# Two graph-attention layers on one core: the later weight loads made timetable steps, and the first and last turns put in a new order

## The chip, the cores and the metric

The kernel runs on one core of a Trainium2 chip. The metric is the device time of one execution in microseconds; the time before is the median of three runs. Five engines work side by side, each through its own list of instructions in order: TensorE (matrix products and transposes, PE in the rows), VectorE (DVE), ScalarE (ACT), GpSimd (POOL) and SyncE (SP), which here only issues transfers. They wait for each other by semaphores.

## What is computed

128 graphs of 128 nodes with 256 features go through two layers. Cut to what matters:

```python
# layer A (x: [128, 128, 256], adj: [128, 128, 128], 8 heads of 32)
q, k, v = x @ Wq.T + bq, x @ Wk.T + bk, x @ Wv.T + bv
pros = softmax(where(adj == 0, -16384.0, q_h @ k_h.T))
z = v_h
for _ in range(4):                       # four hops
    z = 0.9 * (pros @ z) + 0.1 * v_h
x = layernorm(x + z) * gamma + beta
# layer B
nx = layernorm(x) * ln1_g + ln1_b
q, k, v = nx @ wq + bq, nx @ wk + bk, nx @ wv + bv
attn = softmax(q_h @ k_h.T / sqrt(32) + where(adj > 0, 0.1 * adj * adj, -inf))
x1 = x + (attn @ v_h) @ wo + bo
out = x1 + gelu((layernorm(x1) * ln2_g + ln2_b) @ w1 + b1) @ w2 + b2
```

## The kernel before

The graphs are taken in 64 pairs (GB = 2 graphs, 256 rows). Every matrix is held as a high part and a low part of reduced precision, and a product is three products (high by high, low by high, high by low), so one projection of a pair is 12 matrix products of 128x256 (`by_parts`, L377).

All work is cut into named steps, one for each pair: in layer A `lt`, `la`, `lx` load (turned x, adjacency, x), `xs` splits x, `qA kA vA` project, `sA` makes scores, `msA` the mask, `mA..` subtract the mask and take maxima, `eA..` exponentials, `rA wA` normalise, `pA..` turn the probabilities, `z0`..`z3` are the hops, `h0`..`h3` turn a hop's result back. `y i n` are the three norms' parts, `g` scales and shifts, `tB` turns the input of layer B. Layer B has the same names with B, then `pv` (attend), `o` (output), `tC` (turn the normed result), `u0`..`u3` and `c0`..`c3` (up and its low part), `d0 d1` (down), `st` (store). A number behind the point is the pair. Steps without pairs set up: `Wq Wk Wv Wo Wu. Wd.` split layer B's weights into parts (high on ScalarE, low on VectorE, for `Wd.` on GpSimd), `Wf` folds the first norms' shifts into biases with 26 small products on TensorE (L388, L391).

The order is one list (`Timetable.steps`): in the middle each turn runs `ORDER`, steps of six pairs interleaved; the first nine turns are the list `HEAD`, the last eight the list `TAIL`, in which numbers count from the end (`.1` is pair 63). Each engine runs its share of that one list in order (`run`), so a step that waits holds all later steps of its engine. Products go to four PSUM banks in turn (`ring`), so the order of the list also says which eviction frees which bank.

Ahead of the list, SyncE issues the weights of layer A and then, in a fixed order, every other weight, column and row (L308 to L329), with the adjacency of layer B (`adj_B`) and the second pair's x only behind them. `Wf` on VectorE and `g` on GpSimd wait for the semaphore `rest` of the eight columns and rows. The raw weights of layer B lie in tiles that the steps use later: wq, wk, wv, wo in the probabilities of layer B, w1 in `probsT_B`, w2 in `x1b`, `nx`, `n2`, `x2`.

Of the kernel before, what the change touches and what calls it, by code (L numbers as in the profile page):

```python
# [13 lines left out]
P = 128  # L14
# [41 lines left out]
wA1.2 n1.0 z2.1 xv.2 b1.0 i0.1 wA0.2 qA.3 laA.1 h2.1 tB.0 g.1 z3.1 pA10.2 pA11.2 h3.1 rA0.2 y0.1 n0.1 mB00.0 kB.0 xs.4
lt.3 mB01.0 qB.0 kA.3 sB.0 mB10.0 pA00.2 pA01.2 mB11.0 eB00.0 y1.1 vA.3 i1.1 eB10.0 rB1.0 lx.1 eB11.0 vB.0 z0.2 n1.1
eB01.0 laA.2 wB1.0 rB0.0 sA.3 kA.4 h0.2 pB10.0 mA00.3 tB.1 pB11.0 z1.2 pB00.0 mA01.3 pB01.0 eA00.3 h1.2 eA01.3 kB.1
mA10.3 rA0.3 mA11.3 wB0.0 xv.3 pv.0 laA.3 eb.1 wA0.3 z2.2 qB.1 h2.2 msB.1 eA10.3 o.0 pA00.3 y2.0 eA11.3 mB00.1 mB01.1
rA1.3 sB.1 i2.0 laB.1 mB10.1 b1.1 n2.0 z3.2 wA1.3 msA.4 mB11.1 eB00.1 qA.4 vA.4 h3.2 eB10.1 tC.0 eB01.1 laA.4 pA01.3  # L60
# [125 lines left out]
def build(nc, x, xT, adj, WqT, bq, WkT, bk, WvT, bv, gamma, beta, ln1_g, ln1_b, ln2_g, ln2_b,  # L186
# [10 lines left out]
    with ExitStack() as ctx:  # L197
# [108 lines left out]
        def _(sp):  # L306
# [14 lines left out]
            for n, w in (("q", wq), ("k", wk), ("v", wv)):  # L321
                weight(rawB[n], w, "B")
# [608 lines left out]
```

## Time and profile before

| | us |
|---|---|
| median of 3 runs | 2314.32 (2314.19 to 2317.76) |
| the profiled execution | 2317.23 |
| its span in the trace | 2315.4 |
| TensorE busy | 2266.6 |
| ScalarE busy | 1926.8 |
| VectorE busy | 1749.9 |
| GpSimd busy | 1520.4 |

The rows come from the profiled execution; times are from its span's start. Matrix products overlap, so their durations add up to more than the time that they take. A row of the order of time has start, duration, engine, line of the kernel, operation and tiles (out <- in), the number of like instructions and, in brackets, the idle time before it with what ended it. The rows leave the digits of names out: `w_high<-probsT_B` is the split of w1, `h_col` is h1_col or h2_col.

### The profile page before, as it was taken

The page shows a single profiled execution, that of the slowest core. Times are in us where ns is not written, and L with a number is a line of the kernel's source. Part 1 is how long each engine was busy: PE and PEld are TensorE (multiplying, and loading weights), DVE is VectorE, ACT ScalarE, POOL GpSimd, SP SyncE. Part 2 cuts the span into 40 slices and gives each one's busy share as a digit, 9 for nine tenths or more (in the row PEclk, how much of TensorE's full clock was granted, in tenths as well). Part 3 has the DMA queues.
Part 4 walks back from the last instruction along what each step waited for, and adds up shares of the span by engine and source line. Part 5 has one row for each costly group of instructions (what it writes and reads, how often), then busy time and mean ns, then how long its engine had stood idle before and what let it go on. Part 6 is the DMA issues. An engine that isn't in the chain of part 4 may idle for free. (4 is left out here: it accounts for less than half of the span.)

```text
span 2315.4 us, 78263 instructions
## 1 busy us (share of the span) xinstructions
PE 2266.6 (98%) x29492; PEld 2154.3 (93%) x29492; DVE 1749.9 (76%) x6993; ACT 1926.8 (83%) x6478; POOL 1520.4 (66%) x1613
## 2 busy tenths in 40 slices
PE   5999999999999999999999999999999999999997
PEld 5899999999999999999999999999999999999987
DVE  3888777787787787787787787787787787778883
ACT  5788888898898898898898898898888888888874
POOL 4766666676666666667666666666666667676551
PEclk8999999999999999999999999999999999999998
DMA  4110101101101101101101101101101101101000
GB/s 124 32 29 22 39 25 34 38 25 34 39 25 34 38 23 36 38 20 39 39 20 38 38 20 39 38 21 38 39 20 39 38 20 38 38 21 43 16 15 15
DMA packets 95781, 76.88 MB, mean 33 GB/s; under 512 B 9648, under 2 KB 95152, under 8 KB 95408
## 3 DMA queue, kind: packets, MB, share of 16 engines
q1 hardware_dynamic: 94176, 71.73, 10.0%
q8 instruction: 239, 3.92, 0.7%
q14 instruction: 134, 1.10, 0.2%
q10 hardware_dynamic: 1232, 0.14, 0.0%
HBM read 55.06 MB, written 16.78 MB: 31 GB/s over the span
## 5 line engine op out<-in xcount | busy, mean ns | idle before, releaser
L580 ACT ACTIVATE probs<-probs,negmax 128x128 f32<-128x128 f32 x2048 | 797.0, 398 | 28.1 <-DVE negmax L704 22.0
L862 POOL TENSOR_TENSOR probs<-probs,rinv 128x512 f32<-128x512 f32 x512 | 534.3, 1064 | 138.7 <-DVE rinv L718 138.4
L580 ACT ACTIVATION_READ_ACCUMULATOR probs<-probs,negmax 128x1 f32 x2048 | 402.3, 196 | 0.0
L601 ACT ACTIVATE zT<-ring_ps 128x512 f32<-128x512 f32 x256 | 157.8, 617 | 182.4 <-PE ring_ps L459 182.2
L377 PE MATMUL ring_ps<-inT_C_high,w_high 128*128 128x256 f32 x1024 | 302.4, 295 | 5.3 <-DVE inT_C_low L675 4.0
L515 PE MATMUL ring_ps<-w_high,hT_high 128*128 128x256 f32 x1024 | 296.8, 290 | 1.0 <-DVE hT_low L790 1.0
L451 PE MATMUL ring_ps<-ident,probs 128*128 128x128 f32 x2048 | 293.3, 276 | 3.1 <-ACT hT_high L621 1.6
L515 PE MATMUL ring_ps<-w_low,hT_high 128*128 128x256 f32 x1024 | 286.5, 280 | 0.0
L515 PE MATMUL ring_ps<-w_high,hT_low 128*128 128x256 f32 x1024 | 286.2, 279 | 0.0
L377 PE MATMUL ring_ps<-inT_C_high,w_low 128*128 128x256 f32 x1024 | 285.8, 279 | 0.0
L377 PE MATMUL ring_ps<-inT_C_low,w_high 128*128 128x256 f32 x1024 | 285.8, 279 | 0.0
L790 DVE TENSOR_TENSOR hT_low<-hidden,hT_high 128x512 fp32r<-128x512 f32 x256 | 231.4, 905 | 62.5 <-ACT hT_high L621 56.2
L451 PEld LDWEIGHTS ring_ps<-ident,probs 128*128 128x128 f32 x2048 | 227.4, 141 | 29.5 <-issue 26.9
L704 DVE CUSTOM_DVE_ANT_0 probs<-score_ps,mask_B 128x128 f32<-128x128 f32 x1024 | 228.4, 283 | 29.2 <-PE score_ps L442 29.2
L868 POOL TENSOR_TENSOR rstd<-moments,eps 128x2 f32<-128x2 f32 x192 | 39.4, 205 | 313.3 <-DVE moments L773 312.9
L704 DVE CUSTOM_DVE_ANT_0 probs<-score_ps,mask_A 128x128 f32<-128x128 f32 x1024 | 229.5, 283 | 4.3 <-PE score_ps L442 3.1
L621 ACT ACTIVATE hidden<-ring_ps,b_col 128x256 f32<-128x256 f32 x512 | 218.8, 490 | 13.9 <-PE ring_ps L377 9.9
L621 ACT ACTIVATE hT_high<-ring_ps,b_col 128x256 fp32r<-128x256 f32 x512 | 220.9, 503 | 0.0
L459 PE MATMUL ring_ps<-probsT_A,z 128*32 128x128 f32 x6144 | 209.2, 277 | 1.2 <-DVE z L738 1.0
L757 DVE TENSOR_TENSOR x<-ring_ps,x1b 128x512 f32<-128x512 f32 x64 | 44.2, 690 | 209.9 <-PE ring_ps L377 203.6
L377 PEld LDWEIGHTS ring_ps<-inT_C_high,w_high 128*128 128x128 f32 x1024 | 194.7, 190 | 7.9 <-DVE inT_C_low L675 4.8
L377 PEld LDWEIGHTS ring_ps<-inT_C_low,w_high 128*128 128x128 f32 x1024 | 195.2, 191 | 0.0
(150 smaller groups left out, 7378.3 us busy)
## 6 DMA issues: line engine op xcount, KB each, us to landing
xT_sb<-in_xT_dram SPq DMA_DIRECT2D x64, 256.0 KB, 3.1
x_sb<-in_x_dram SPq DMA_DIRECT2D x64, 256.0 KB, 2.8
out_dram<-x SPq DMA_DIRECT2D x128, 128.0 KB, 1.9
adj_A<-in_adj_dram SPq DMA_DIRECT2D x64, 128.0 KB, 3.1
adj_B<-in_adj_dram SPq DMA_DIRECT2D x64, 128.0 KB, 2.3
probsT_B<-in_L_gnn_w_dram SPq DMA_DIRECT2D x1, 1024.0 KB, 7.8
qT_B<-in_L_gnn_Wq_dram SPq DMA_DIRECT2D x1, 256.0 KB, 3.6
kT_B<-in_L_gnn_Wk_dram SPq DMA_DIRECT2D x1, 256.0 KB, 4.8
```

Source lines behind the costliest of these rows:

```text
L377: mm = pe.matmul(dst, left(a, kc), right(b, kc), start=(n == 0), stop=(n == len(pairs) - 1))
L451: mm = pe.transpose(ring(name, g)[:, r * P:(r + 1) * P], probs[:, UNIT[l, b], half * HR + r, :], ident[:, :])
L459: mm = pe.matmul(ring(name, g)[r * HD:(r + 1) * HD, (b * C + c) * P:(b * C + c + 1) * P], src[:, b, h * HD:(h + 1) * HD], prT[:, b, h, :], ...
L515: mm = pe.matmul(ring(name, g)[:, 0:H], hT[a][:, f, b * P:(b + 1) * P], w2_p[c][:, f, :], start=(n == 0), stop=(n == len(pairs) - 1))
L580: e = act.activation(probs[:, u, h, :], probs[:, u, h, :], ACT.Exp, bias=negmax[:, u, h:h + 1], scale=-1.0, accum_out=sums[:, u, h:h + 1])
L601: act.activation(zT[k][:, :, :, :], ring(name, g).rearrange("p (b c n) -> p b c n", b=GB, c=C), ACT.Copy).then_inc(s_out[name], 1)
L621: e = act.activation(dst[:, i, :], ring(name, g)[:, i * T:(i + 1) * T], ACT.Gelu, bias=b1_col[:, 2 * f + i:2 * f + i + 1])
L704: t = dve.tensor_tensor_reduce(probs[:, u, h, :], score_ps[:, r, (b * C + half) * P:(b * C + half + 1) * P], mask[l][:, b, :], -1.0, HIGHE ...
L757: dve.tensor_tensor(x2[:, :, :], ring(name, g).rearrange("p (b n) -> p b n", b=GB), x1b[:, :, :], ALU.add).then_inc(s_out[name], 1)
L790: dve.tensor_tensor(hT[1][:, 2 * f:2 * f + 2, :], hidden[:, f % 2, :, :], hT[0][:, 2 * f:2 * f + 2, :], ALU.subtract).then_inc(s_h_low, 1)
L862: pool.tensor_tensor(probs[:, u, hs, :], probs[:, u, hs, :], rinv[:, u, hs].unsqueeze(2).to_broadcast([P, HR, P]), ALU.mult).then_inc(s_pr ...
L868: pool.tensor_tensor(rstd[n][:, :, :], moments[n][:, :, 1:2], eps[:, :].unsqueeze(1).to_broadcast([P, GB, 1]), ALU.add).then_inc(s_shifted ...
```

## The change

Two things are edited. First, the loads behind layer A's weights become six steps of the list: `Lo` (wo), `LB` (wq, wk, wv), `Lu` (w1 and its two columns), `Lc` (three columns and the row bvB), `Ld` (w2), `Lr` (four rows), each put somewhere among the loads of the first pairs; `laA.0` and `lx.0`, which had been issued ahead of the list, are steps too, and the turned x of pair 0 is issued first of all. The semaphore `rest` becomes `columns` (for `Wf`) and `rows` (for `g`). Second, `HEAD` and `TAIL` are written in a new order; `ORDER` and both numbers of turns stay.

```diff
 HEAD = """
-eb.0 qA.0 lx.0 laB.0 xs.0 laA.0 kA.0 eA00.0 vA.0 mA00.0 sA.0 msA.0 eA01.0 xs.1 mA01.0 lt.0 qA.1 lt.1 mA10.0 mA11.0
...
+Lo.0 xs.0 Wo.0 Wq.0 Wv.0 Wk.0 msA.0 qA.0 LB.0 eb.0 xs.1 laA.0 laB.0 kA.0 mA00.0 Wu1.0 vA.0 eA00.0 eA01.0 msB.0 mA01.0
...
-SET_UP = {"Wf": ("fold",), "Wo": ("split_o",)}
+SET_UP = {"LB": ("load_proj",), "Lu": ("load_up",), "Lo": ("load_wo",), "Ld": ("load_down",), "Lc": ("load_columns",),
+          "Lr": ("load_rows",), "Wf": ("fold",), "Wo": ("split_o",)}
...
-            weight(rawA["q"][:, :, :], WqT, "Aq")
             sp.dma_start(xT_sb[:, :, :], xT_v[0]).then_inc(s_xT, 16)
-            weight(rawA["k"][:, :, :], WkT, "Ak")
-            weight(rawA["v"][:, :, :], WvT, "Av")
-            sp.dma_start(adj_sb["A"][:, :, :], adj_v[0]).then_inc(s_adj["A"], 16)
-            for n, w in (("q", wq), ("k", wk), ("v", wv)):
-                weight(rawB[n], w, "B")
-            weight(w1_raw, w1, "up")
-            column(h2_col, ln2_b, "up")
-            column(g2_col, ln2_g, "up")
-            sp.dma_start(x_sb[:, :, :], x_v[0]).then_inc(s_x, 16)
-            weight(rawB["o"], wo, "o")
-            for f, t in enumerate(w2_raw):
...
+            for n, w in (("q", WqT), ("k", WkT), ("v", WvT)):
+                weight(rawA[n][:, :, :], w, "A" + n)
+
+            def load_proj(name, g):
+                for n, w in (("q", wq), ("k", wk), ("v", wv)):
+                    weight(rawB[n], w, "B")
+
+            def load_up(name, g):
+                weight(w1_raw, w1, "up")
+                column(h2_col, ln2_b, "up")
+                column(g2_col, ln2_g, "up")
...
+            def load_columns(name, g):
+                for t, w in ((colB["q"], lbq), (colB["k"], lbk), (b1_col, b1)):
+                    column(t, w, "columns")
+                row(bvB_row, lbv, "columns")
+
+            def load_rows(name, g):
+                for t, w in ((gamma_row, gamma), (beta_row, beta), (bo_row, bo), (b2_row, b2)):
+                    row(t, w, "rows")
...
-                if g or l == "B":
-                    sp.dma_start(adj_sb[l][:, :, :], adj_v[g]).then_inc(s_adj[l], 16)
+                sp.dma_start(adj_sb[l][:, :, :], adj_v[g]).then_inc(s_adj[l], 16)
...
-                dve.wait_ge(s_in["rest"], 16 * 8)
+                dve.wait_ge(s_in["columns"], 16 * 4)
...
-                    pool.wait_ge(s_in["rest"], 16 * 8)
+                    pool.wait_ge(s_in["rows"], 16 * 4)
```

SyncE's transfers, from wo or from the last rows of the constants to the second pair's turned x. Before, adj_B stands behind all constants:

```order
L314 DMA bvB_row<-in_L1_gnn_bv_dram 128x256
L314 DMA gamma_row<-in_L0_gnn_gamma_dram 128x256
L314 DMA beta_row<-in_L0_gnn_beta_dram 128x256
L314 DMA bo_row<-in_L1_gnn_bo_dram 128x256
L314 DMA b2_row<-in_L1_gnn_b2_dram 128x256
L344 DMA adj_B<-in_adj_dram 128x2x128
L338 DMA xT_sb<-in_xT_dram 128x2x256 x2
```

And now, with `probs` the raw wo, wq, wk, wv and `probsT_B` the raw w1:

```order
L310 DMA probs<-in_L1_gnn_wo_dram 128x2x256
L310 DMA probs<-in_L1_gnn_wq_dram 128x2x256
L310 DMA probs<-in_L1_gnn_wk_dram 128x2x256
L310 DMA probs<-in_L1_gnn_wv_dram 128x2x256
L356 DMA adj_A<-in_adj_dram 128x2x128
L356 DMA adj_B<-in_adj_dram 128x2x128
L310 DMA probsT_B<-in_L1_gnn_w1_dram 128x2x1024
L313 DMA h2_col<-in_L1_gnn_ln2_b_dram 128x2x1
L313 DMA g2_col<-in_L1_gnn_ln2_g_dram 128x2x1
L351 DMA xT_sb<-in_xT_dram 128x2x256
```

Both adjacencies and the turned x of pair 1 have moved ahead of the columns, the rows and w2.

ScalarE from the split of layer A's weight v to pair 0's exponentials, before:

```order
L530 ACTIVATE wA_v_high<-v_B 128x512
L572 ACTIVATE qT_A<-ring_ps,colA_q 128x256 x2
L572 ACTIVATE kT_A<-ring_ps,colA_k 128x256 x2
L580 ACTIVATE probs,sums<-probs,negmax 128x128 x8
L572 ACTIVATE qT_A<-ring_ps,colA_q 128x256 x2
```

And now:

```order
L543 ACTIVATE wA_v_high<-v_B 128x512
L553 ACTIVATE wo_high<-probs 128x512
L548 ACTIVATE wB_q_high<-probs,g1_col 128x256 x2
L548 ACTIVATE wB_v_high<-probs,g1_col 128x256 x2
L548 ACTIVATE wB_k_high<-probs,g1_col 128x256 x2
L585 ACTIVATE qT_A<-ring_ps,colA_q 128x256 x2
L585 ACTIVATE kT_A<-ring_ps,colA_k 128x256 x2
L557 ACTIVATE w1_high<-probsT_B,g2_col 128x1024
L593 ACTIVATE probs,sums<-probs,negmax 128x128 x16
```

Four splits stand ahead of the evictions of pair 0's q and k, a fifth ahead of its exponentials. On TensorE `Wf` (now L401 and L404) stands right behind the scores of pair 0 and ahead of pair 1's projections; before it stood between hops of pairs 0 and 1.

TensorE near the end, from the output product of pair 61 to the values of pair 62 (`zT`, `z`: the last pair's hops; `n2`: the normed result, turned by `tC`), before:

```order
L377 MATMUL ring_ps<-wo_high,oT_low 128x256
L459 MATMUL ring_ps<-probsT_A1,z1 32x128 x16
L479 MATMUL ring_ps<-ident,zT2 128x128 x4
L451 MATMUL ring_ps<-ident,probs 128x128 x4
L459 MATMUL ring_ps<-probsT_A1,z2 32x128 x16
L451 MATMUL ring_ps<-ident,probs 128x128 x4
L479 MATMUL ring_ps<-ident,zT3 128x128 x4
L402 MATMUL ring_ps<-ident,n2 128x128 x4
L377 MATMUL ring_ps<-wB_v_high,inT_B_high 128x256
```

And now:

```order
L390 MATMUL ring_ps<-wo_high,oT_low 128x256
L455 MATMUL score_ps<-kT_B,qT_B 128x128 x16
L415 MATMUL ring_ps<-ident,n2 128x128 x4
L390 MATMUL ring_ps<-wB_v_high,inT_B_high 128x256
L390 MATMUL ring_ps<-wB_v_low,inT_B_high 128x256
```

The last pair's hops and the turned probabilities no longer stand between the output product and the turn; the scores of pair 62 do.

## Rows read from the trace of the kernel before

**Rows 1.** Stretches: us, busy of PE, PEld, DVE, ACT, POOL; clock; DMA share; GB/s.

```profile
0.00:40.00 40.00, 19.97 (x160) 18.75 (x160) 10.44 (x57) 15.33 (x55) 15.12 (x23) 0.83 0.56 167
40.00:80.00 40.00, 35.67 (x448) 31.05 (x448) 28.24 (x91) 27.10 (x87) 27.87 (x28) 0.83 0.13 36
80.00:240.00 160.00, 157.01 (x2054) 146.27 (x2053) 133.82 (x516) 136.92 (x471) 107.70 (x113) 1.00 0.09 25
1000.00:1900.00 900.00, 900.00 (x11858) 859.87 (x11857) 689.70 (x2814) 771.64 (x2610) 609.06 (x647) 1.00 0.11 33
2200.00:2250.00 50.00, 46.12 (x544) 42.71 (x542) 40.80 (x131) 37.41 (x118) 29.60 (x33) 1.00 0.05 16
2250.00:2290.00 40.00, 32.51 (x319) 30.28 (x318) 21.88 (x69) 22.73 (x68) 13.00 (x14) 0.91 0.04 11
```

**Rows 2.** Order of time, TensorE: scores of pairs 0 and 1.

```profile
14.68 1.17 PE L442 MATMUL score_ps<-kT_A,qT_A 32*128 32x128 f32 x32
27.83 0.58 PE L377 MATMUL ring_ps<-inT_A_high,wA_q_high 128*128 128x256 f32 x1 [11.97 <-POOL inT_A_low L843]
...
35.03 1.17 PE L442 MATMUL score_ps<-kT_A,qT_A 32*128 32x128 f32 x32
```

**Rows 3.** Order of time, VectorE, at the first maximum.

```profile
25.07 0.42 DVE L670 SCALAR_TENSOR_TENSOR edges<-adj_B 128x256 f32<-128x256 int32 x1 [15.69 <-DMA adj_B<-in_adj_dram]
...
26.01 0.28 DVE L704 CUSTOM_DVE_ANT_0 probs<-score_ps,mask_A 128x128 f32<-128x128 f32 x1
```

**Rows 4.** Order of time, SyncE's queue: issue times of wv, w1 and adj_B.

```profile
4.49 0.77 SPq L308 DMA_DIRECT2D probs<-in_L_gnn_wv_dram  x1
5.31 0.84 SPq L308 DMA_DIRECT2D probsT_B<-in_L_gnn_w_dram  x1
...
19.58 0.43 SPq L344 DMA_DIRECT2D adj_B<-in_adj_dram  x1
```

**Rows 5.** Order of time, TensorE: hops, Wf's first row, the turn of pair 0.

```profile
42.15 1.08 PE L459 MATMUL ring_ps<-probsT_A,v_A 128*32 128x128 f32 x32
...
55.02 2.00 PE L459 MATMUL ring_ps<-probsT_A,z 128*32 128x128 f32 x32
...
61.79 1.84 PE L388 MATMUL ring_ps<-h_col,probs 128*128 128x1 f32 x16
...
71.20 1.94 PE L459 MATMUL ring_ps<-probsT_A,z 128*32 128x128 f32 x32
...
75.86 0.60 PE L402 MATMUL ring_ps<-ident,nx 128*128 128x128 f32 x4
```

**Rows 6.** A stretch as in rows 1, during and after Wf.

```profile
66.00:74.00 8.00, 8.00 (x56) 6.69 (x57) 6.26 (x22) 3.14 (x12) 4.34 (x6) 0.50 0.30 83
```

**Rows 7.** DMA issues: transfer, queue, count, KB, us from issue to landing.

```profile
probsT_B<-in_L_gnn_w_dram SPq DMA_DIRECT2D x1, 1024.0 KB, 7.8
...
probs<-in_L_gnn_wv_dram SPq DMA_DIRECT2D x1, 256.0 KB, 7.0
```

**Rows 8.** Order of time: splits of layer B's weights on ScalarE and on VectorE.

```profile
48.51 0.90 ACT L535 ACTIVATE wB_q_high<-probs,g_col 128x256 fp32r<-128x256 f32 x2
...
49.44 2.75 DVE L653 SCALAR_TENSOR_TENSOR wB_q_low<-probs,g_col,wB_q_high 128x256 fp32r<-128x256 f32 x2 [0.22 <-ACT wB_q_high L535]
...
51.71 1.14 ACT L544 ACTIVATE w_high<-probsT_B,g_col 128x1024 fp32r<-128x1024 f32 x1
...
60.36 0.85 DVE L653 SCALAR_TENSOR_TENSOR wB_k_low<-probs,g_col,wB_k_high 128x256 fp32r<-128x256 f32 x2
```

**Rows 9.** The page's costliest groups: busy us, mean ns, idle before; exponentials, hop copies.

```profile
L580 ACT ACTIVATE probs<-probs,negmax 128x128 f32<-128x128 f32 x2048 | 797.0, 398 | 28.1 <-DVE negmax L704 22.0
...
L601 ACT ACTIVATE zT<-ring_ps 128x512 f32<-128x512 f32 x256 | 157.8, 617 | 182.4 <-PE ring_ps L459 182.2
```

**Rows 10.** Order of time, pair 62 near the end: result's eviction, then its turn on TensorE.

```profile
2263.96 0.69 DVE L757 TENSOR_TENSOR x<-ring_ps,x1b 128x512 f32<-128x512 f32 x1 [3.67 <-PE ring_ps L377]
...
2269.34 0.78 PE L402 MATMUL ring_ps<-ident,n 128*128 128x128 f32 x4 [2.71 <-DVE n L784]
```

More of the change, by code:

```diff
@@ L56 @@
[L56 to L60, printed above, removed]
@@ L78 @@
+mA10.7 n1.5 eA01.7 d0.3 z2.6 pv.4 tB.5 mA11.7 rA0.7 eA10.7 wA0.6 eA11.7 i2.3 d1.3 rA1.7 laB.5 kB.5 st.2 qB.5 o.4 lx.6
+sB.5 wB0.4 i0.5 wB1.4 y2.4 pA10.7 mB00.5 pA00.7 g.5 mB01.5 eB00.5 msB.5 pA11.7 pA01.7 h2.6 n2.4 i1.5 qA.8 mB10.5
+eB01.5 laB.6 kA.8 b2.3 lt.8 z3.6 st.3 rB0.5 mB11.5 xv.6
 """
@@ L101 @@
[L101 to L104 removed]
+tC.8 xs.4 h3.6 wA0.5 z0.5 laA.4 lx.5 y0.6 vB.7 wA1.5 eB10.7 eB11.7 xv.5 n0.6 u0.8 msA.4 u1.8 rB1.7 h0.5 c0.8 i2.8
@@ L105 @@
+mB01.1 mB10.1 n2.2 mB11.1 eB01.1 rB0.1 tC.2 g.1 vB.1 eB10.1 eB11.1 rB1.1 u0.2 b2.3 c0.2 c1.2 u1.2 i1.1 pB10.1 pB00.1
+u2.2 pB01.1 u3.2 pB11.1 c2.2 c3.2 wB1.2 pv.1 d0.2 wB0.2 d1.2 o.1 y2.1 st.2 n2.1 msB.1 tC.1 i2.2 u0.1 b1.1 wB0.1 b2.2
+c0.1 c1.1 u1.1 wB1.1 c2.1 i2.1 u2.1 c3.1 u3.1 d0.1 b2.1 st.1 d1.1
 """
@@ L266, in build @@
         s_const0, s_const = sem("s_const0"), sem("s_const")
-        s_in = {n: sem(f"s_in_{n}") for n in ("Aq", "Ak", "Av", "colA", "bvA", "B", "o", "up", "down", "rest")}
+        s_in = {n: sem(f"s_in_{n}") for n in ("Aq", "Ak", "Av", "colA", "bvA", "B", "o", "up", "down", "columns", "rows")}
         s_whighA, s_whigh, s_wA = sem("s_whighA"), sem("s_whigh"), sem("s_wA")
@@ L314, in row, with load_wo, load_down @@
                 sp.dma_start(t[:, :], w.partition_broadcast(P)).then_inc(s_in[signal], 16)
-            weight(rawA["q"][:, :, :], WqT, "Aq")
             sp.dma_start(xT_sb[:, :, :], xT_v[0]).then_inc(s_xT, 16)
-            weight(rawA["k"][:, :, :], WkT, "Ak")
-            weight(rawA["v"][:, :, :], WvT, "Av")
-            sp.dma_start(adj_sb["A"][:, :, :], adj_v[0]).then_inc(s_adj["A"], 16)
-            for n, w in (("q", wq), ("k", wk), ("v", wv)):
-                weight(rawB[n], w, "B")
-            weight(w1_raw, w1, "up")
-            column(h2_col, ln2_b, "up")
-            column(g2_col, ln2_g, "up")
-            sp.dma_start(x_sb[:, :, :], x_v[0]).then_inc(s_x, 16)
-            weight(rawB["o"], wo, "o")
-            for f, t in enumerate(w2_raw):
-                sp.dma_start(t[:, :, :], w2.rearrange("(c p) n -> p c n", p=P)[:, 2 * f:2 * f + 2, :]).then_inc(s_in["down"], 16)
-            for t, w in ((colB["q"], lbq), (colB["k"], lbk), (b1_col, b1)):
-                column(t, w, "rest")
-            for t, w in ((bvB_row, lbv), (gamma_row, gamma), (beta_row, beta), (bo_row, bo), (b2_row, b2)):
-                row(t, w, "rest")
+            for n, w in (("q", WqT), ("k", WkT), ("v", WvT)):
[7 more added lines that the diff above has]
+                column(g2_col, ln2_g, "up")
+            def load_wo(name, g):
+                weight(rawB["o"], wo, "o")
+            def load_down(name, g):
+                for f, t in enumerate(w2_raw):
+                    sp.dma_start(t[:, :, :], w2.rearrange("(c p) n -> p c n", p=P)[:, 2 * f:2 * f + 2, :])\
+                        .then_inc(s_in["down"], 16)
+            def load_columns(name, g):
[5 more added lines that the diff above has]
+                    row(t, w, "rows")
             def load_turned(name, g):
@@ L348, in load_x @@
                     sp.wait_ge(s_xv, g)
-                    sp.dma_start(x_sb[:, :, :], x_v[g]).then_inc(s_x, 16)
+                sp.dma_start(x_sb[:, :, :], x_v[g]).then_inc(s_x, 16)
             def store(name, g):
@@ L354, in store @@
                     sp.dma_start(out_v[g][:, b, :], x2[:, b, :]).then_inc(s_stored, 16)
-            run({"load_turned": load_turned, "load_adj": load_adj, "load_x": load_x, "store": store})
+            run({"load_proj": load_proj, "load_up": load_up, "load_wo": load_wo, "load_down": load_down,
+                 "load_columns": load_columns, "load_rows": load_rows, "load_turned": load_turned, "load_adj": load_adj, "load_x": load_x, "store": store})
             sp.wait_ge(s_stored, 16 * GB * G)
```

88 lines of the change are left out of this document (43 added, 45 removed).

## The prediction

> **What bounds the kernel now.** I read the busy time stage by stage first. In the middle TensorE is busy 900.00 of 900.00 us, ScalarE 771.64 [rows 1]: TensorE is the bound there, and its order there (ORDER) is not edited. So time can only be had where TensorE stands still or runs at half its clock. It lacks 20.0 us of the first 40, 4.3 of the next 40, 3.0 from 80 to 240, 3.9 from 2200 to 2250 and 7.5 from 2250 to 2290 [rows 1]; the rest is the first load and the last pair's final chain, of which the order of the steps is the same after the edit.
>
> Then the order of time at the start. TensorE runs the scores of pair 0 at 14.68 and its next product at 27.83, an idle 11.97 us put down to inT_A_low [rows 2]. VectorE sat 15.69 us on edges, for adj_B, and the first maximum ran at 26.01 [rows 3]. The order of loads explains both: adj_B is issued at 19.58, behind 25 other loads [rows 4], and the next xT behind that. Later the constants' folding (step Wf, 26 small products) takes TensorE from 61.79 to 71.20, with the next hop behind it [rows 5]; from 66 to 74 the granted clock was 0.50 [rows 6], that is 1.2 GHz.
>
> **The change, part by part.** The changed program holds the same arithmetic; loads and steps trade places.
>
> *Loads.* adj_A and adj_B of pair 0 now come behind wv, ahead of w1; x of pair 0, w2, the columns and the rows come later. What wv needs ahead of it grows by 128 KB (wo for adj_A), what w1 needs by 384 KB (both adjacencies and wo, less adj_A's old place). wv was issued at 4.49 and landed 7.0 later, w1 at 5.31 and 7.8 later [rows 4, 7], so 1024 KB cost 13.1 - 11.5 = 1.6 us: wv lands at 11.7, w1 at 13.7. The xT of pair 1 stands right behind w1 and its two columns instead of behind w2 and all rows.
>
> *The splits of the second layer's weights.* ScalarE now does Wo, Wq, Wv, Wk ahead of the eviction of pair 0's q and k. A split of two halves took 0.90 [rows 8]: three of them from 11.7 end at 14.4, two evictions of the same shape (0.9 each) at 16.2. The scores of pair 0 move from 14.68 to 16.2: 1.5 us later, a loss. VectorE has the same splits ahead of its maxima. Beside GpSimd's work one took 2.75 us, later one 0.85 [rows 8]. At 0.85 they end with ScalarE's and cost nothing; at 2.75 three end at 20.7, 3.3 us after the scores. I take 0.85, since GpSimd then has a mask and the pair 1 halves of x and nothing else, and keep 3.3 for the range; most of that is hidden, as pair 0's probabilities are wanted on TensorE at 34 only.
>
> The Trainium skill, SBUF — State Buffer, section "SBUF: two separate sides", says that VectorE and GpSimd share a port pair under an exclusive lock, so that one waits for the other's whole instruction. The two durations of the same split agree with that; by it each of the three could wait once, which is the 2.75 above.
>
> *The first maxima and Wf.* Scores end at 17.4 (1.17 long, [rows 2]), and the maxima follow at 17.4 instead of 26.01: 8.6 us earlier. Wf stands behind the scores in TensorE's list and has its operands by then. I give it its old 71.20 - 61.79 = 9.4 us [rows 5]: 17.4 to 26.8, in a stretch where TensorE stood still. That is the main gain: 9.4 us leave a stretch in which hops and projections queued behind them. Meanwhile ScalarE and VectorE do pair 0's exponentials (16 of 398 ns, [rows 9]) and one 128x1024 split (1.14 on ScalarE, [rows 8]), done near 26.
>
> *To the first hop.* Behind Wf stand the 36 products of q, v, k of pair 1. They took 27.83 to 35.03, 7.2 us, mostly at 1.2 GHz [rows 2], 0.20 each: now 26.8 to 34.0. From 35.03 to the first hop at 42.15 [rows 2, 5] were 7.1 us: the scores, four turns of probabilities and 24 products that the new list puts later; those at half of 0.20 to all of it are 2.4 to 4.8, I take 2.6 (the clock was up by then). First hop: 34.0 + 4.5 = 38.5, before 42.15.
>
> *To the turn of the second layer's input (tB of pair 0, before at 75.86 [rows 5]).* TensorE has 21 us of work in between (7 hops of 1.08, 5 projections of 12 products at 0.10, scores of 1.17, 11 turns of at most 0.60 [rows 2, 5]); ScalarE decides. Its list from the first hop's copy to that turn holds 14 activations of 128x512 (hop copies, turned probabilities, four splits of w2) at 617 ns, 32 exponentials at 398 ns [rows 9], four pairs of projection evictions at 0.9 and a split of 1.14 [rows 8]: 8.6 + 12.7 + 3.6 + 1.1 = 26.0 us. The hop's product ends at 39.6 (1.08, [rows 5]), so the turn, which doesn't wait for the last copy, counts from 39.6 + 26.0 - 0.6 = 65. It has been passed by k of pair 3 and the last hop of pair 1, 1.3 + 1.1 = 2.4 us more work done than before. Lead: 75.9 - 65 + 2.4 = 13.3 us. ScalarE will not run 26 us without a wait: it lacked 12.9 of the 40 us from 40 to 80 [rows 1], most of it while Wf or a slow clock held TensorE. I take 2 us: lead **11**. All four compute engines have done the same share by then, so from there to the middle the lead stays; the 3.0 us still idle from 80 to 240 are the most that can be added, and as much can be lost. Bounds: 5 (ScalarE waits 8 us) to 17 (3.0 more, no waits, Wf 3 us shorter at the full clock).
>
> *Later loads at nothing.* w2 waits in SP's queue behind the mask of pair 1, near 27, and is split after 44; the rows behind pair 2's x, near 40, wanted at about 56. SP's queue holds the next xT behind both; if that cover goes, each us of late loading is a us of that stage.
>
> *The tail.* The loss to be had is 3.9 + 7.5 us idle [rows 1] and, at a mean clock of 0.91 over 40 us, some 3 us of slow products: 14. The new list brings the last pair's first layer earlier, so that it no longer fills waits. Between the output product of pair 61 and the turn of its normed result now stands only pair 62's scores. The same chain at pair 62 took 2263.96 to 2269.34 [rows 10], 5.4 us; less the scores' 1.2 that is 4.2 idle, then about 1.6 before the first up-product; once more 4.2 at pair 62, and 2 while ScalarE sets the pace of the up-products: 12.0 to 13. Gain: 1 us, bounds -4 (both waits bring the clock down, 2 us each) and +4 (the idle of the steps before them vanishes).
>
> **Sum.** 11 + 1 = 12 us off the profiled execution's 2317.23 (span 2315.4 and 1.8 around it): 2305.2. That execution lies 2.9 above the median 2314.32, so the median forecast is 2302.3, some 0.5%. About 0.2%, 4.6 us, is what a measurement of this kernel can tell from no change.
>
> **The rivals.**
> 1. *ScalarE takes the lead back.* From 80 to 240 it is busy 136.92 of 160 us [rows 1]; if the new order makes TensorE wait for exponentials there as it waits for weights now, 4 to 9 of the 11 us go. Against: ScalarE's own list is ahead by as much. Gain 3 to 8: 2306 to 2311, taken at 2309. 10%.
> 2. *The tail idles more.* The two thin places at pairs 61 and 62 cost 4 more than reckoned: gain 8, 2306. 7%.
> 3. *The early gap isn't filled:* w1 or the two columns land no earlier than adj_B did (25), and Wf starts there, 8 us late; 2310. Against: w1 landed at 13.1. 3%.
> 4. *Slower: TensorE stays at 1.2 GHz.* From 17 to 65 the new list is 1-column products, then hops with gaps between them. In before a hop of 1.08 took 2.00 at 55.02 [rows 5], and the clock fell in Wf although TensorE was busy [rows 6]. If it stays down from 34 to 65, 21 us of products double; gaps of 6 us (27 less 21) take up some of it, so 15 us are lost and the result is 3 slower, 2317; it decides from 12 us of extra slow products. Against: at 42.15, between waits too, the hop took 1.08. 4%.
> 5. *Better:* Wf at the full clock and few waits of ScalarE: gain 17 to 22, 2295. 8%.
>
> The Trainium skill, TensorE: Matmul & The Clock Gate, section "What's actually happening" of part 1, takes the half clock for the default, which activity releases. By it the hops between gaps are where rival 4 would come from; the trace has both outcomes, slow at 55.02 and full at 42.15.
>
> **How the numbers follow.** The forecast case (gain 8 to 17) has 68%. The range leaves out rival 4, half of rival 5 and the worst of 1 and 3, some 12% in all: 2294 to 2310, gains of 20 to 4. Faster by over 0.2% are the forecast, 5, 2, and six of the ten of rival 1: 0.89. Within 0.2%: the rest of 1, rival 3 and a little of 4: 0.08. Slower: 0.03.
>
> **What would show it.** Right: first maximum near 17 to 21, Wf between 17 and 28, first hop before 40, the turn of pair 0's second layer before 68, the 80 to 240 stretch no emptier than by 6 us, and the last 100 us within 4 us of before. Wrong: pair 0's scores after 20 (splits or loads late), the turn after 72 (ScalarE waits), a granted clock of 0.5 over more than 12 us from 34 to 65, or idle over 4.2 us ahead of the turns of pairs 61 and 62.

## The result, and the profile after

| | before | after |
|---|---|---|
| median of 5 runs each, same chip, us | 2314.66 (2314.19 to 2317.76) | 2305.67 (2303.54 to 2309.67) |
| the profiled execution, its span | 2317.23, 2315.4 | 2309.67, 2307.9 |

The ratio is 0.996, 95% interval 0.9945 to 0.9974: 9.0 us, some 0.4%, faster. The forecast was 12 us and 2302.3; the measured time lies 3.4 us above it and within the range.

Stretches of the changed kernel (columns as in [rows 1]); from 80 us on TensorE is as full as before:

```profile
0.00:40.00 40.00, 30.76 (x236) 29.48 (x236) 15.29 (x68) 18.29 (x55) 18.86 (x27) 0.79 0.56 160
40.00:80.00 40.00, 35.06 (x493) 30.68 (x494) 27.96 (x127) 30.32 (x110) 28.17 (x29) 0.91 0.11 34
80.00:240.00 160.00, 157.19 (x2085) 146.81 (x2084) 129.43 (x502) 136.26 (x468) 113.74 (x118) 1.00 0.11 33
```

TensorE is busy 30.76 of the first 40 us instead of 19.97. SyncE's queue shows why: adj_B is issued at 6.02 and no longer at 19.58 [rows 4], the turned x of pair 1 at 8.83.

```profile
6.02 0.67 SPq L356 DMA_DIRECT2D adj_B<-in_adj_dram  x1
6.74 0.58 SPq L310 DMA_DIRECT2D probsT_B<-in_L_gnn_w_dram  x1
...
8.83 1.05 SPq L351 DMA_DIRECT2D xT_sb<-in_xT_dram  x1
```

ScalarE and VectorE of the changed kernel, in order of time; these answer [rows 3]. ScalarE waits 2.06 us for wv, splits, evicts, and later stands still for 6.47 us because pair 1's projections are behind Wf. VectorE's 15.69 us wait for adj_B is gone:

```profile
11.88 0.91 ACT L548 ACTIVATE wB_q_high<-probs,g_col 128x256 fp32r<-128x256 f32 x2 [2.06 <-DMA probs<-in_L_gnn_wv_dram]
...
32.70 0.84 ACT L585 ACTIVATE qT_A<-ring_ps,colA_q 128x256 f32<-128x256 f32 x2 [6.47 <-PE ring_ps L390]
```

```profile
12.83 0.88 DVE L666 SCALAR_TENSOR_TENSOR wB_q_low<-probs,g_col,wB_q_high 128x256 fp32r<-128x256 f32 x2 [2.27 <-ACT wB_q_high L548]
...
15.22 0.42 DVE L683 SCALAR_TENSOR_TENSOR edges<-adj_B 128x256 f32<-128x256 int32 x1
17.90 0.29 DVE L717 CUSTOM_DVE_ANT_0 probs<-score_ps,mask_A 128x128 f32<-128x128 f32 x1 [2.27 <-PE score_ps L455]
```

TensorE of the changed kernel, against [rows 2, 5]: scores of pair 0, the three rows of Wf, the first hop, the turn of pair 0's second layer.

```profile
15.98 1.88 PE L455 MATMUL score_ps<-kT_A,qT_A 32*128 32x128 f32 x32 [1.84 <-ACT kT_A L585]
17.79 3.57 PE L401 MATMUL ring_ps<-h_col,probs 128*128 128x1 f32 x16
21.22 6.96 PE L401 MATMUL ring_ps<-h_col,probsT_B 128*128 128x1 f32 x32
28.05 2.05 PE L404 MATMUL ring_ps<-probs,h_col 128*128 128x256 f32 x4
...
38.59 1.08 PE L472 MATMUL ring_ps<-probsT_A,v_A 128*32 128x128 f32 x32
...
66.98 1.11 PE L415 MATMUL ring_ps<-ident,nx 128*128 128x128 f32 x4
```

Wf takes from 17.79 to 30.10, 12.3 us, all of it at the lower clock. The stretches of 5 us (clock in the third column from the end) show it, and a second fall at the turn of pair 0, behind waits:

```profile
15.00:20.00 5.00, 4.02 (x43) 3.83 (x43) 2.73 (x12) 3.11 (x10) 3.24 (x4) 0.63 0.49 85
20.00:25.00 5.00, 5.00 (x25) 5.00 (x25) 3.36 (x27) 4.01 (x23) 2.15 (x3) 0.50 0.34 109
25.00:30.00 5.00, 5.00 (x20) 4.64 (x21) 0.00 (x0) 1.23 (x7) 1.58 (x2) 0.50 0.42 121
30.00:35.00 5.00, 5.00 (x32) 5.00 (x31) 1.44 (x7) 0.84 (x2) 3.76 (x4) 0.67 0.39 117
60.00:65.00 5.00, 2.40 (x42) 1.57 (x40) 3.16 (x15) 4.82 (x21) 4.76 (x6) 0.90 0.00 0
65.00:70.00 5.00, 4.88 (x46) 4.38 (x47) 3.59 (x8) 4.33 (x13) 4.92 (x5) 0.50 0.02 5
```

In the middle the order is the same in both, so the same pair's output eviction on VectorE gives the lead that the head has won. Before, then after:

```profile
1015.28 0.69 DVE L757 TENSOR_TENSOR x<-ring_ps,x1b 128x512 f32<-128x512 f32 x1 [3.83 <-PE ring_ps L377]
```

```profile
1005.60 0.69 DVE L770 TENSOR_TENSOR x<-ring_ps,x1b 128x512 f32<-128x512 f32 x1 [3.83 <-PE ring_ps L390]
```

The lead is 9.7 us. The spans differ by 2315.4 - 2307.9 = 7.5, so 2.2 of the 9.7 are gone by the end. The last 100 us of each, before and then after:

```profile
2215.40:2315.40 100.00, 81.53 (x812) 75.95 (x810) 55.18 (x153) 54.73 (x157) 33.62 (x35) 0.91 0.04 13
```

```profile
2207.90:2307.90 100.00, 79.96 (x771) 75.80 (x769) 53.64 (x157) 52.72 (x154) 35.00 (x38) 0.90 0.05 16
```

TensorE is 1.6 us less busy there, at about the same clock. Its two longest waits ahead of the last chain stand at the turns of pairs 61 and 62:

```profile
2233.47 1.12 PE L415 MATMUL ring_ps<-ident,n 128*128 128x128 f32 x4 [5.00 <-DVE n L797]
...
2262.48 1.12 PE L415 MATMUL ring_ps<-ident,n 128*128 128x128 f32 x4 [4.62 <-DVE n L797]
```

Before, the turn of pair 61 did not wait, and that of pair 62 waited 2.71 [rows 10], with another 2.60 ahead of the up-product behind it:

```profile
2241.91 0.60 PE L402 MATMUL ring_ps<-ident,n 128*128 128x128 f32 x4
```

### The profile page after: what moved, and what is told of

It reads as the page before. It is cut to its first block and busy times, and to the rows that moved or that the text cites. A ratio compares the mean times of both kernels' runs of the same rounds, so it can differ in the third digit from the quotient of the medians.

```text
span 2307.9 us, 78264 instructions
## 1 busy us (share of the span) xinstructions
PE 2267.6 (98%) x29492; PEld 2157.3 (93%) x29492; DVE 1745.3 (76%) x6993; ACT 1925.3 (83%) x6478; POOL 1526.8 (66%) x1613
## 3 DMA queue, kind: packets, MB, share of 16 engines
q1 hardware_dynamic: 94176, 71.73, 10.1%
## 5 line engine op out<-in xcount | busy, mean ns | idle before, releaser
L593 ACT ACTIVATE probs<-probs,negmax 128x128 f32<-128x128 f32 x2048 | 796.0, 396 | 19.6 <-DVE negmax L717 13.6
```

The source lines that it names most:

```text
L593: e = act.activation(probs[:, u, h, :], probs[:, u, h, :], ACT.Exp, bias=negmax[:, u, h:h + 1], scale=-1.0, accum_out=sums[:, u, h:h + 1])
```

## The experiments

There are eleven runs in three groups, each group on one chip with the kernel before beside it. Gains below are against the before of their own group (medians 2316.80, 2316.65, 2315.03; four runs, four, three).

| kernel | us | gain | ratio, interval |
|---|---|---|---|
| new head, old tail | 2305.08 | 11.7 | 0.9954 [0.9942, 0.9967] |
| old head, new tail | 2318.62 | -1.8 | 1.0009 [1.0, 1.0018] |
| loads as steps alone | 2312.97 | 3.8 | 0.9986 [0.9977, 0.9995] |
| after, Wf late | 2308.29 | 8.5 | 0.9968 [0.9955, 0.998] |
| loads alone, w2 earlier | 2309.35 | 7.3 | 0.9967 [0.9954, 0.9979] |
| new head, old tail, Wf behind pair 1's projections | 2305.17 | 11.5 | 0.9948 [0.9934, 0.9961] |
| new head, old tail, splits late | 2303.02 | 13.6 | 0.9941 [0.9928, 0.9953] |
| new head, old tail, most of Wf left out | 2299.90 | 16.8 | 0.9928 [0.9916, 0.994] |
| after, again | 2305.64 | 9.4 | 0.9958 [0.9945, 0.997] |
| splits late, again | 2302.43 | 12.6 | 0.9948 [0.9934, 0.9962] |
| splits late, columns first | 2301.83 | 13.2 | 0.9944 [0.9931, 0.9956] |

### Head and tail apart

The changed kernel with the old `TAIL` (the diff), and the kernel before with the new one (the same turned round):

```diff
 TAIL = """
-tC.8 xs.4 h3.6 wA0.5 z0.5 laA.4 lx.5 y0.6 vB.7 wA1.5 eB10.7 eB11.7 xv.5 n0.6 u0.8 msA.4 u1.8 rB1.7 h0.5 c0.8 i2.8
...
+laA.4 lt.3 h3.6 xs.4 wA0.5 tC.8 y0.6 eB10.7 z0.5 wA1.5 vA.4 eB11.7 eb.6 vB.7 h0.5 u0.8 sA.4 mA00.4 n0.6 z1.5 pB00.7
...
```

> The changed program with the old TAIL: only the loads and the first nine turns are new. Theory T (the head gives all, the new tail costs): the changed program's middle stands 9.7 us earlier than before's and its last 300 us are some 2 us longer, so this run should be 9 to 11 us faster than before and about 2 us faster than the changed program. Rival U (the two tails are worth the same, the 2 us are chance of the clock): within 1 us of the changed program.

> The kernel before with the new TAIL only. Theory T: 1 to 4 us slower than before, idle of 4 to 5 us ahead of the turns of pairs 61 and 62 with a fall of the clock behind at least one. Rival U: within 1 us of before. Rival V (my forecast's term): 1 us faster.

The head gives 11.7, the tail takes 1.8 (interval 0 to 4.2). Their sum, 9.9, is close to the 9.0 and 9.4 of the whole. The eviction in the middle (1015.28 before) parts the two more finely: from it to the end of the span are 1299.9 to 1300.9 us in the nine profiles with the old tail, and 1301.1 to 1302.3 in the four with the new one. The means differ by 1.4. The old head with the new tail also has the two waits, and the clock behind them was 0.50 (2240 to 2246) and 0.55 to 0.59 (2270 to 2274):

```profile
2240.61 1.11 PE L402 MATMUL ring_ps<-ident,n 128*128 128x128 f32 x4 [5.01 <-DVE n L784]
...
2269.89 0.86 PE L402 MATMUL ring_ps<-ident,n 128*128 128x128 f32 x4 [4.62 <-DVE n L784]
```

So the gain is the head's, and the new tail costs 1 to 2 us (theory T).

### The loads alone, and w2 in their order

The old head with the load steps put in, otherwise unchanged; then the same with `Ld` (w2) ahead of two adjacencies. The same steps are taken out where the old list had them further on.

```diff
 HEAD = """
+Lo.0 LB.0 laA.0 laB.0 lt.0 Lu.0 lt.1 Lc.0 laA.1 lt.2 lx.0 laB.1 laA.2 Ld.0 lx.1 lt.3 lx.2 Lr.0 laA.3
-eb.0 qA.0 lx.0 laB.0 xs.0 laA.0 kA.0 eA00.0 vA.0 mA00.0 sA.0 msA.0 eA01.0 xs.1 mA01.0 lt.0 qA.1 lt.1 mA10.0 mA11.0
+eb.0 qA.0 xs.0 kA.0 eA00.0 vA.0 mA00.0 sA.0 msA.0 eA01.0 xs.1 mA01.0 qA.1 mA10.0 mA11.0
...
```

```diff
-Lo.0 LB.0 laA.0 laB.0 lt.0 Lu.0 lt.1 Lc.0 laA.1 lt.2 lx.0 laB.1 laA.2 Ld.0 lx.1 lt.3 lx.2 Lr.0 laA.3
+Lo.0 LB.0 laA.0 laB.0 lt.0 Lu.0 lt.1 Lc.0 laA.1 lt.2 lx.0 Ld.0 laB.1 laA.2 lx.1 lt.3 lx.2 Lr.0 laA.3
```

> The new order of loads with the old order of all other steps in HEAD, and the old TAIL: Wf stays late, weight splits stay late. Theory A (the gain is the removed wait for the loads; Wf's new place only fills what that leaves): pair 1's projections start near 18 us instead of 27.8, and the run gains 6 to 10 us, nearly as much as the whole new head. Theory B (the gain is Wf moved out of the way of the hops): the first gap shrinks but hops and Wf queue as before, gain 0 to 3 us.

> Loads as steps and the old order of everything else, as in the loads-only run, but with w2 issued ahead of the adjacency of layer B and the third pair's adjacency instead of behind them. In the loads-only run the first hop came at 32.80 and then ScalarE waited 6.33 us for w2, with TensorE idle 7.72. Theory L (the loads alone open the gap, and only that wait hid it): the wait goes, the hop's turn comes near 34.5, and the time is 7 to 10 us below the kernel before, within 2 us of the new list with its fold left late. Theory O (the new order of the steps is needed, above all the splits ahead of the first scores): the time stays 2 to 5 us below the kernel before, because ScalarE's and VectorE's splits still stand between the hops.

The first of the two gave 3.8, between theory A's 6 to 10 and theory B's 0 to 3, and less than its early rows promised. TensorE in order of time: the first hop is at 32.80, before 42.15 [rows 5], and then the turn of its result waits.

```profile
32.80 1.08 PE L473 MATMUL ring_ps<-probsT_A,v_A 128*32 128x128 f32 x32
41.60 1.11 PE L493 MATMUL ring_ps<-ident,zT 128*128 128x128 f32 x4 [7.72 <-ACT zT L615]
```

ScalarE in the same run has a split of w2 ahead of that hop's copy, and w2, issued behind loads that wait for their tiles to come free, isn't there:

```profile
39.70 0.63 ACT L562 ACTIVATE w_high<-n 128x512 fp32r<-128x512 f32 x1 [6.33 <-DMA x<-in_L_gnn_w_dram]
```

With w2 issued earlier, in the second kernel, the wait is gone and TensorE goes on:

```profile
18.37 0.39 PE L391 MATMUL ring_ps<-inT_A_high,wA_q_high 128*128 128x256 f32 x1 [3.34 <-POOL inT_A_low L857]
...
34.32 1.08 PE L473 MATMUL ring_ps<-probsT_A,v_A 128*32 128x128 f32 x32
36.31 0.66 PE L493 MATMUL ring_ps<-ident,zT 128*128 128x128 f32 x4 [0.91 <-ACT zT L615]
```

It gains 7.3 (interval 4.9 to 10.4), as theory L (7 to 10) said and not theory O. So the loads alone, with the old order of all else and Wf in its old place, bring some two thirds of the head's 11.7: pair 1's projections begin at 18.37 instead of 27.83 [rows 2]. The two kernels ran on two chips and their intervals just touch, so the 3.5 us between them rest on the row of the wait as much as on the medians.

### What the place of Wf is worth

The changed kernel with `Wf` moved back between hops of pair 1; the new head with `Wf` behind pair 1's projections; and the new head with Wf's 24 products of 1 column (12 sums of two) left out and one product of 12 columns in their place.

```diff
-wA0.0 eA10.0 sA.0 msA.1 mA10.0 mA11.0 lt.0 rA0.0 wA1.0 xv.0 Wf.0 rA1.0 xs.2 eA11.0 qA.1 vA.1 kA.1 xv.1 pA00.0 pA01.0
+wA0.0 eA10.0 sA.0 msA.1 mA10.0 mA11.0 lt.0 rA0.0 wA1.0 xv.0 rA1.0 xs.2 eA11.0 qA.1 vA.1 kA.1 xv.1 pA00.0 pA01.0
...
-z2.1 i1.0 y1.0 h2.1
+Wf.0 z2.1 i1.0 y1.0 h2.1
```

```diff
-xv.0 Wf.0 rA1.0 xs.2 eA11.0 qA.1 vA.1 kA.1 xv.1
+xv.0 rA1.0 xs.2 eA11.0 qA.1 vA.1 kA.1 Wf.0 xv.1
```

```diff
-                for n, (w, h, m) in enumerate([(rawB["q"], h1_col, c) for c in range(C)] + [(rawB["k"], h1_col, c) for c in range(C)]
-                                              + [(w1_raw, h2_col, f) for f in range(FC)]):
-                    for kc in range(C):
-                        pe.matmul(ring(name, g)[:, n:n + 1], w[:, kc, m * P:(m + 1) * P], h[:, kc:kc + 1],
-                                  start=(kc == 0), stop=(kc == C - 1))
+                pe.matmul(ring(name, g)[:, 0:2 * C + FC], w1_raw[:, 0, 0:P], h2_col[:, 0:1].to_broadcast([P, 2 * C + FC]),
+                          start=True, stop=True)
```

> The changed program with one step moved: Wf back between the hops of pairs 0 and 1, where the kernel before had it. Theory A: pair 1's projections start near 18.5 us, right behind its inputs, and the time is within 3 us of the changed program. Theory B: Wf stands in the way again, 6 to 9 us slower than the changed program.

> The new head and the old tail, with one step moved: the fold Wf stands behind the three projections of pair 1 instead of ahead of them. Theory C (ScalarE sets the pace here, and it stands still from 26 to 33 because the projections of pair 1 wait behind Wf): ScalarE gets pair 1's q and k some 10 us earlier, the turned probabilities wait for Wf instead, and the time is 2 to 4 us below the new head with the old tail. Theory D (TensorE's own 12 us of Wf are on the path wherever they stand among the first 33 us): within 1 us of it.

> The new head and the old tail, with the 24 sums of 1-column products of Wf left out of the computation and one 12-column product in their place; Wf's two 256-column products stay. It prices Wf where it now stands. Theory P (Wf's 10 to 12 us are on the path, since pair 1's projections stand behind it): the time is 7 to 11 us below the new head with the old tail. Theory Q (Wf fills a stretch in which TensorE would wait, as the prediction has it): 0 to 4 us below. Between them, the part of Wf that the gap hides is 12 us less the difference.

With Wf late the time rises by 2.6 over the changed kernel (2308.29 against 2305.67, measured in two groups; by the ratios 1.9 and, against the changed kernel's second run, 2.3; the intervals overlap). That is theory A's "within 3" and not theory B's 6 to 9. The changed kernel's second profile and the one with Wf late show the bargain on TensorE. First the changed kernel again: Wf, the hop z2 of pair 0, the turn of pair 0's second layer.

```profile
16.67 1.95 PE L401 MATMUL ring_ps<-h_col,probs 128*128 128x1 f32 x16
18.48 6.41 PE L401 MATMUL ring_ps<-h_col,probsT_B 128*128 128x1 f32 x32
24.75 2.05 PE L404 MATMUL ring_ps<-probs,h_col 128*128 128x256 f32 x4
...
42.66 1.08 PE L472 MATMUL ring_ps<-probsT_A,z 128*32 128x128 f32 x32 [0.34 <-DVE z L751]
...
63.69 1.12 PE L415 MATMUL ring_ps<-ident,nx 128*128 128x128 f32 x4
```

Then with Wf late:

```profile
38.49 1.08 PE L472 MATMUL ring_ps<-probsT_A,z 128*32 128x128 f32 x32 [0.34 <-DVE z L751]
...
52.65 1.84 PE L401 MATMUL ring_ps<-h_col,probs 128*128 128x1 f32 x16
54.36 4.11 PE L401 MATMUL ring_ps<-h_col,probsT_B 128*128 128x1 f32 x32
58.33 2.05 PE L404 MATMUL ring_ps<-probs,h_col 128*128 128x256 f32 x4
...
66.73 1.12 PE L415 MATMUL ring_ps<-ident,nx 128*128 128x128 f32 x4
```

Without Wf ahead of it the hop z2 of pair 0 is 4.2 us earlier (38.49, not 42.66): that is what Wf costs in its new place in this profile, because pair 1's projections queue behind it. In the changed kernel's first profile, with its longer Wf, the hop is at 46.25, 7.8 later. Later Wf takes 52.65 to 60.3, 7.7 us, and the turn is 3.0 later (66.73, not 63.69; 66.98 in the first profile). So Wf costs 4 to 8 us in the new place and some 7 in the old one; in neither is it free.

Leaving out the 1-column products, which lasted 16.85 to 24.96, 8.1 us, in the new head with the old tail, gains 5.0 over it (2299.90 and 2305.08, each against its own before; by the ratios 6.0): some 2 to 3 of the 8.1 lie in a gap. That lies between the two theories' ranges; more than half of the 8.1 is on the path. Part of the 5 to 6 is the clock's and not Wf's own length, as pair 1's projections ran faster behind it: 35 products took 4.1 us from 20.41, against 5.2 from 27.02. How much of the total that is was not separated.

Put behind pair 1's projections Wf costs the same within the runs' spread (11.5 and 11.7, theory D): the theory in which ScalarE's 6.47 us of standing still were worth 2 to 4 us falls, as the turned probabilities then wait for Wf instead.

### The splits' place, and the columns of w1

The new head with the old tail, and the splits of wq, wv, wk behind pair 0's projections. Then the same with the two columns of w1 issued ahead of it.

```diff
-Lo.0 xs.0 Wo.0 Wq.0 Wv.0 Wk.0 msA.0 qA.0 LB.0 eb.0 xs.1 laA.0 laB.0 kA.0 mA00.0 Wu1.0 vA.0 eA00.0 eA01.0 msB.0 mA01.0
+Lo.0 xs.0 Wo.0 msA.0 qA.0 LB.0 eb.0 xs.1 laA.0 laB.0 kA.0 Wq.0 Wv.0 Wk.0 mA00.0 Wu1.0 vA.0 eA00.0 eA01.0 msB.0 mA01.0
```

```diff
-                weight(w1_raw, w1, "up")
                 column(h2_col, ln2_b, "up")
                 column(g2_col, ln2_g, "up")
+                weight(w1_raw, w1, "up")
```

> The new head and the old tail, with the splits of wq, wv and wk moved from ahead of the projections of pair 0 to behind them, so that the evictions of pair 0's q and k stand ahead of the splits on ScalarE. The prediction counted the splits' place as a loss of 1.5 us. Theory E (that loss is on the path): scores of pair 0 at 14.4 instead of 15.7 to 16.0, and the time 1 to 2 us lower. Theory F (the maxima then wait for VectorE's splits as long as they waited for the scores): scores at 14.4, the first maximum still at 17 to 18, the time within 0.7 us.

> The changed kernel itself, so that the two others of this call have it beside them on the same chip. By its earlier runs it is 7 to 11 us below the kernel before.

> The new head, the old tail, and the splits of wq, wv, wk behind the projections of pair 0, once more, now beside the changed kernel. If its two parts add up (the old tail 1 to 2 us, the earlier scores 1 to 2 us), it is 2 to 4 us below the changed kernel; if they overlap in the spread of the runs, less than 1.

> The same kernel, with the two columns of w1 issued ahead of w1 instead of behind it. With the splits late, the scores of pair 0 ended at 14.8 and Wf waited 1.32 us for the second column until 16.10. Theory G (the columns' own late landing sets Wf's start): Wf starts near 15 and the time is 0.5 to 1.5 us below the kernel with the splits late. Theory H (w1 lands as late as its columns, so the order of the three doesn't matter): Wf at 15.5 to 16.5 and the time within 0.5 us of it.

With the splits late the scores stand at 13.61, without a wait (TensorE, first of the two runs), and 2.1 before the new head's 15.74. Wf now waits for the second column of w1:

```profile
13.61 1.17 PE L455 MATMUL score_ps<-kT_A,qT_A 32*128 32x128 f32 x32
16.10 1.92 PE L401 MATMUL ring_ps<-h_col,probs 128*128 128x1 f32 x16 [1.32 <-DMA g_col<-in_L_gnn_ln_g_dram]
```

Little of that reaches VectorE, as theory F had it: the first maximum came at 16.36 and, in the second run, at 17.07, right behind VectorE's three splits, against 16.98 in the new head. Wf gains more, 16.10 and 15.82 against 16.85.

Beside the changed kernel on the same chip it is 3.2 faster (2302.43, 2301.14 to 2304.93, against 2305.64, 2304.18 to 2305.98). That is what the old tail (1 to 2) and the earlier scores (1 to 2) were to make together. The share of the splits alone isn't separated by a run of its own on one chip: the first of the two runs beats the new head by 1.9, at ratios whose intervals overlap, and 3.2 less the tail's 1.4 is 1.8. That fits the prediction's loss of 1.5, but is not clear of the spread.

With the columns first, Wf starts at 15.73, against 15.82 in the second of the two runs, and waits for w1 itself:

```profile
15.73 1.92 PE L401 MATMUL ring_ps<-h_col,probs 128*128 128x1 f32 x16 [0.90 <-DMA probsT_B<-in_L_gnn_w_dram]
```

The time is 0.6 below that run's, and the two ranges of runs overlap; the order of the three loads hardly matters. By Wf's start that is theory H, though 0.6 lies just outside its 0.5. But w1 does not land as late as its columns by itself. Issued first, it landed at 14.6 (7.12 + 7.5) and the second column at 15.7 (8.15 + 7.5); issued last, it landed at 15.6 (8.20 + 7.4) and the columns by 13.3. Whichever of the three is last lands near 15.6. This kernel, at 2301.83 (ratio 0.9944 to before), is the fastest of those that compute everything: 3.8 below the changed kernel, beside which it ran.

## Why the prediction was right, and where it was wrong

**The bound and the loads: right.** Time was to be had only at the two ends; the 80 to 240 stretch is unchanged (157.01 and 157.19 busy). wv was to land at 11.7; ScalarE's split of wq, which waits for it, starts at 11.88. w1 was to land at 13.7: issued at 6.74 and 7.9 us on its way, it lands at 14.6, 0.9 late. Its split also waits for its second column, which lands at 15.85 (8.05 + 7.8), just as ScalarE is done with its evictions (15.83): the delay is hidden in this kernel, but without a margin. Pair 0's scores: 16.2 said, 15.98 seen (15.57 in the second profile). VectorE's splits took 0.88 each, as chosen (0.85), not 2.75; GpSimd ran only one mask beside them, 12.34 to 13.43.

**Wf: wrong in its length and in what it is worth.** It was given its old 9.4 us. It took 12.3 and, in the second profile, 10.1. And the sentence "That is the main gain" failed: the stretch in which TensorE stood still was indeed filled, but the products of pair 1 could have filled it as well, once adj_B and the turned x of pair 1 were there. The loads alone gain 7.3, Wf's place some 2 to 3; the 1 to 2 that are left of the head's 11.7 were not separated.

**First hop: right, by two misses that cancel.** 38.5 said, 38.59 seen. Wf ended 3.3 later than said (30.10, not 26.8). The 36 products behind it took 5.5 (30.1 to 35.65) instead of 7.2, because the clock was back at 1.00 from 34 on. The rest up to the hop took 2.9 instead of 4.5: before, at the full clock too, that stretch held two waits of 0.23 and 0.34 for the turned probabilities, which are gone, and its 24 products had taken 3.2 and not the 2.6 that were taken off. In the second profile, with a shorter Wf, the hop is at 34.98.

**The lead: right in size, and again by misses that cancel.** 11 said. By the profiles of the old head (1015.28 and, in the run with the new tail, 1012.91) and of the new one (1005.60, 1001.92 in the second, 1002.17 with the old tail) the middle is 7.3 to 13.4 earlier, 10.9 between the means. The median gain of the new head with the old tail is 11.7. The turn of pair 0 came at 66.98 and 63.69 around the 65 that ScalarE's list gave. From the first hop's copy to that turn (columns as in [rows 1]):

```profile
39.73:66.98 27.25, 22.73 (x360) 19.09 (x360) 18.24 (x82) 22.78 (x83) 19.21 (x21) 0.95 0.17 53
```

ScalarE was busy 22.78 us and not 26.0, since its instructions overlap (one starts at 43.31 and lasts 0.82, the next starts at 44.02), and it stood still for 4.5 us and not 2. Nor did it decide alone: TensorE was as busy, 22.73.

**The tail: the term that was mis-sized.** +1 was taken, with -4 to +4 as bounds; -1.4 (between the means from the middle to the end) to -1.8 (alone) was measured. The waits ahead of the turns of pairs 61 and 62 were reckoned at 4.2 each and are 5.00 and 4.62, which the prediction had named as a sign of being wrong. They are 1.2 of the 2.4 to 2.8 that the term is off; where the rest went was not found. This is rival 2's mechanism, at some 2.5 of its 4 us; with it the 12 become 9.2 to 9.6, beside 9.0 and 9.4 measured.

**The other rivals.** Rival 1 (ScalarE takes the lead back between 80 and 240) did not happen; that stretch is as full as it was. Rival 3 did not either: w1 landed at 14.6 and its second column at 15.85. Rival 4's clock fell, at 64 to 71 in the first profile, but stayed at 0.50 for some 7 us and not for 31. Rival 5 wanted Wf at the full clock; in every run shown here the clock was at 0.50 by Wf's end. What it would give is bounded by the run without the 1-column products, 5 to 6 us.

## What to carry to other kernels

When one late load holds several engines, price the load by a run of the load order alone: here it was worth 7 of the 11.7 us, and the work that was moved into the gap only 2 to 3, since the products behind it could have filled the gap too. A load turned into a step also takes its place in the queue: w2 behind two loads that waited for their tiles cost 3.5 us of the gain until it was put ahead of them. And a step moved into a gap still holds everything that queues behind it, so count what comes next on that engine, not only the idle time ahead.

## What the runs showed of the hardware that was not expected

- **The granted clock was low, and fell, while TensorE was fully busy.** From 20 to 30 us it was busy 10.00 of 10.00 us, mostly with 1-column products, and the clock was 0.50, that is 1.2 GHz. In that profile the clock had fallen at 16 to 17, right behind the gap of 1.84 us ahead of the scores. But with Wf late TensorE had not waited since 49.68 when Wf began at 52.65, and the clock went to 0.50 at 57 to 58, some 5 us into it. The Trainium skill, TensorE: Matmul & The Clock Gate, section "What's actually happening" of part 1, says that activity releases the lower clock; by these rows a TensorE that never waits can still be at it.
- **Where the clock falls differs between runs of one program.** The changed kernel's second profile, in the same four stretches from 15 to 35 us:

```profile
15.00:20.00 5.00, 4.43 (x58) 4.34 (x59) 3.43 (x14) 3.22 (x11) 3.63 (x3) 0.91 0.46 91
20.00:25.00 5.00, 5.00 (x24) 5.00 (x25) 2.58 (x25) 4.28 (x23) 3.14 (x5) 0.50 0.31 101
25.00:30.00 5.00, 5.00 (x23) 4.64 (x24) 0.90 (x6) 1.04 (x5) 3.01 (x4) 0.57 0.60 151
30.00:35.00 5.00, 5.00 (x70) 4.71 (x69) 2.07 (x3) 2.14 (x5) 4.68 (x5) 1.00 0.42 140
```

  It has 0.91 and 1.00 where the first had 0.63 and 0.67. Its first hop is 3.6 us ahead of the first profile's, its middle (1001.92) 3.7 and its end 4.0: most of what parts these two profiles arose there. So a difference of under 4 us between positions in two single profiles decides nothing here; the medians, and stretches that begin behind the head, say more.
- **One transfer held SyncE's queue.** The row bvB, spread to 128 partitions, took 3.23 us to issue (11.93 to 15.16) where its neighbours took 0.4 to 1.1. In the kernel before it took 2.67, and the four rows behind it, spread in the same way, 0.43 each: the shape alone is not the reason, and the cause stays open. Whether the next adjacency, issued at 15.21, mattered was not tried.
- **The low split of w1 on VectorE took 1.28 us in the changed kernel and 2.38 with the splits late**, both beside GpSimd work. With the splits late it began as GpSimd's low part of pair 1's x did:

```profile
17.20 2.38 DVE L676 SCALAR_TENSOR_TENSOR w_low<-probsT_B,g_col,w_high 128x1024 fp32r<-128x1024 f32 x1
17.24 1.27 POOL L856 TENSOR_TENSOR inT_A_low<-xT_sb,inT_A_high 128x512 fp32r<-128x512 f32 x1
```

  Six of the profiles (the new head with the old tail, Wf late, the changed kernel's second, and all three with the splits late) have the split beginning with that GpSimd instruction or while it ran. In all six the split ended 1.07 to 1.09 us after it, however early it had begun, and so took 1.45 to 2.38. GpSimd's next instruction, a mask, took 1.93 there. In three others (the changed kernel's first, Wf behind pair 1's projections, most of Wf left out) the split began behind that end; it took 1.28 to 1.36, and the mask 1.07. The Trainium skill, SBUF — State Buffer, section "SBUF: two separate sides", has VectorE and GpSimd lock each other out of a shared port for a whole instruction. The six agree. In the three the mask had begun first (18.56 to 19.63 in the changed kernel, the split at 18.75), and by that rule the split would have waited for it; it did not, and what makes the difference is not shown.
